# Output projection's norm in blocks of four tokens, LayerNorm and mean in two parts, earlier first loads, key sums on GpSimd, last convolution tap on ScalarE

**Trace summary.** The page is one execution under the profiler, slowest core; times in us unless marked ns, Lnnn a source line. Parts: engine busy times, 40 slices in busy tenths (PEclk is TensorE's granted clock), DMA queues, the critical chain, the costliest instruction groups (busy, mean ns, idle before and its releaser), DMA issues. The chain is left out here.

```text
span 1589.2 us, 12623 instructions
## 1 busy us (share of the span) xinstructions
PE 1275.8 (80%) x4244; PEld 747.0 (47%) x4244; DVE 1231.9 (78%) x1980; ACT 425.5 (27%) x645; POOL 142.9 (9%) x64
## 2 busy tenths in 40 slices
PE   2980777733988769498599999899988695999997
PEld 1540333322545446245366666565544363666664
DVE  4799999998999976869989999977999866330111
ACT  2443101000001133453533232230011343432332
POOL 0000112110212200000001111101212100000000
PEclk9995899976999889789799999999999897999999
DMA  4000011010211121300023222303111100623221
GB/s 159 1 7 0 40 53 44 36 53 0 93 53 40 40 111 54 113 0 7 14 95 97 98 94 67 106 33 126 53 53 40 53 1 6 217 75 124 80 80 66
DMA packets 52112, 98.69 MB, mean 62 GB/s; under 512 B 4689, under 2 KB 40018, under 8 KB 50898
## 3 DMA queue, kind: packets, MB, share of 16 engines
q1 hardware_dynamic: 52050, 97.91, 17.5%
HBM read 75.87 MB, written 22.02 MB: 62 GB/s over the span
## 5 line engine op out<-in xcount | busy, mean ns | idle before, releaser
L635 PE MATMUL ps<-kz 128*128 128x256 f32 x1024 | 243.8, 381 | 14.2 <-ACT kz L836 12.5
L621 PE MATMUL ps<-kz 128*128 128x512 f32 x512 | 245.4, 603 | 6.2 <-DVE coef L1026 4.1
L635 PEld LDWEIGHTS ps<-kz 128*128 128x128 f32 x1024 | 195.2, 191 | 96.8 <-issue 60.7
L527 PE MATMUL ps<-wshare,uT 128*128 128x512 f32 x512 | 230.1, 603 | 0.0
L836 ACT ACTIVATE kz<-ps,small 128x512 f32<-128x512 f32 x128 | 87.6, 686 | 303.5 <-PE ps L621 303.2
L458 PE MATMUL ps<-wshare,xnT 128*128 128x512 f32 x256 | 119.1, 609 | 56.1 <-ACT ps L699 56.1
L527 PEld LDWEIGHTS ps<-wshare,uT 128*128 128x128 f32 x512 | 96.7, 194 | 110.4 <-issue 110.4
L621 PEld LDWEIGHTS ps<-kz 128*128 128x128 f32 x512 | 99.2, 194 | 84.6 <-issue 74.5
L890 POOL TENSOR_TENSOR work<-work 128x1024 f32<-128x1024 f32 x28 | 66.8, 2387 | 710.9 <-DVE work L1313 412.4
L768 ACT ACTIVATE kz<-ps 128x512 f32<-128x512 f32 x32 | 19.1, 597 | 358.2 <-PE ps L512 358.2
L1573 DVE TENSOR_TENSOR kz<-ps,b_s 128x256 f32<-128x256 f32 x16 | 6.3, 413 | 135.9 <-PE ps L635 135.9
(11 more groups left out here) (263 smaller groups left out, 1933.1 us busy)
## 6 DMA issues: line engine op xcount, KB each, us to landing
kz<-in_w SPq DMA_DIRECT2D x128, 256.0 KB, 3.0
kap_d<-kz SPq DMA_DIRECT2D x26, 512.0 KB, 2.7
kz<-kap_d SPq DMA_DIRECT2D x26, 512.0 KB, 3.2
uT<-in_x SPq DMA_DIRECT2D x8, 512.0 KB, 5.4
wshare<-in_wq SPq DMA_DIRECT2D x2, 2048.0 KB, 7.8
kz<-in_x SPq DMA_DIRECT2D x2, 2048.0 KB, 7.9
coef<-in_x SPq DMA_DIRECT2D x2, 2048.0 KB, 7.8
wshare<-in_wk SPq DMA_DIRECT2D x2, 1024.0 KB, 11.2
```

Of the source, the lines that this page charges most:

```text
L527: t = mm(ps[:, 2 * (j % 2) + c, :], uT3[:, k, j * P:(j + 1) * P], wq_s[:, k, c, :], start=(k == 0), stop=(k == KI - 1))
L621: t = mm(ps[:, 4 + i % 2, :], w1_r[r][:, k, (f % 2) * P:(f % 2 + 1) * P], x2T[:, k, n * 512:(n + 1) * 512], start=(k == 0), stop=(k == KM ...
L635: t = mm(ps[:, 6 + q // 2, (q % 2) * DM:(q % 2 + 1) * DM], hbuf(i)[:, q * P:(q + 1) * P], w2_r[r][:, f % 2, :], start=(f == 0 and q % 2 == ...
```

**Starting point.**

| what | before |
|---|---|
| time, median of 3 runs (lowest to highest) | 1590.58 us (1589.28 to 1590.63) |
| the profiled execution's own time | 1591.3 us |
| its span | 1589.2 us |
| mean granted TensorE clock, share of full | 0.922 |
| busy: PE, DVE, ACT, POOL | 1275.8, 1231.9, 425.5, 142.9 us |

**Reference program.**

```python
xn   = rmsnorm(layernorm(x)) * rms_w
z, K, V = split(xn @ in_proj_W.T + in_proj_b)
u    = silu(causal_conv4(V, conv_w) + conv_b)      # 4 taps per channel
# decays, rotations, gates of 32 heads from u; then over time, per channel:
Sr   = rotate(S)                                   # 2 x 2 per token and head
S    = Sr + beta * (v - sum(k * Sr)) * k
y    = group_norm(sum(Q * S)) * silu(z) + D * u
x1   = x + layernorm(layernorm(x) + y @ out_W.T)   # first residual sum
x2   = layernorm(x1)
ex, w = top2(softmax)(mean(x2, tokens) @ Wr)       # one choice per batch
out  = x1 + layernorm(sum_e w_e * (gelu(x2 @ W1_e + b1_e) @ W2_e + b2_e))
```

**Patch.** Five things:

- The engines start after two loads (identity, column constants) instead of nine; the other seven are waited for later, and ScalarE's fixed steps on `dtc_s` come after the values.
- Last tap of the convolution: ScalarE evicts each block of values twice, once scaled by the tap and with a bias into `uT`, once as before; VectorE adds the other three taps.
- In pass 1 of batch 0 VectorE multiplies the key two steps ahead, GpSimd makes its sum, and TensorE's products of the keys go one step ahead of the state's updates.
- The first LayerNorm and the residual sum go by blocks of four tokens, between the gates, with a square root for each block on ScalarE.
- The second LayerNorm goes in a part of twelve tokens and one of four, and the mean's products start after the first part.

Declarations of semaphores and some changed counts of waits are left out:

```diff
...
@@ -328,8 +334,8 @@
...
             load_x(0)
-            load(ident[:], ident_d[:])
-            load(col[:], cols[:])
+            sp.dma_start(ident[:], ident_d[:]).then_inc(first_loaded, 16)
+            sp.dma_start(col[:], cols[:]).then_inc(first_loaded, 16)
             load_wa(0)
@@ -430,6 +436,7 @@
...
             def head_projections(b):
+                pe.wait_ge(consts_loaded, 16 * 7)
                 for j in range(L):
@@ -472,9 +479,16 @@
...
                         token_u(b, i, L - 1 - i)
-                        key(b, i)
-                        if b == 0:
-                            update(i - 1)
+                        if b > 0:
+                            key(b, i)
+                        else:
+                            if i == 1:
+                                key(b, 1)
+                                update(0)
+                            if i + 1 < L:
+                                key(b, i + 1)
+                            if i >= 2:
+                                update(i - 1)
                     elif b > 0:
@@ -527,7 +541,7 @@
...
                     t.then_inc(kq_ready, 1)
-                    if j == 0:
+                    if j == (1 if b == 0 else 0):
                         turn_starts(b)
@@ -576,8 +590,9 @@
...
                 pe.wait_ge(o_used, b * L + L)
-                pe.wait_ge(ln_ready, b * 2 + 2)
                 for j in range(L):
+                    if j % 12 == 0:
+                        pe.wait_ge(ln_ready, b * 2 + 1 + j // 12)
                     mm(ps[0:1, 4, 0:DM], rs2[:, j:j + 1], x1_tok[:, j], start=(j == 0), stop=(j == L - 1))
@@ -644,7 +659,7 @@
...
-            pe.wait_ge(consts_loaded, 16 * 9)
+            pe.wait_ge(first_loaded, 16 * 2)
             pe.wait_ge(const_ready, 1)
...
@@ -702,6 +717,10 @@
...
                     act.wait_ge(v_ready, b * NV + i + 1)
+                    if b == 0 and i == 0:
+                        act.wait_ge(tap_ready, 1)
+                    af(uT3[:, g, n * 512:(n + 1) * 512], ps[:, i % 4, :], ACT.Identity,
+                       scale=col[:, C_CW + 4 * g + 3:C_CW + 4 * g + 4], bias=tapb[:, g:g + 1])
                     af(vbuf[g][:, 3 + 4 * n:7 + 4 * n, :],
@@ -716,6 +735,9 @@
...
                         silu_u(0)
+                if b == 0:
+                    act.wait_ge(consts_loaded, 16 * 7)
+                    fixed_steps()
                 key_bias(b, 0)
@@ -792,18 +814,43 @@
...
                 act.wait_ge(gn_ready, b + 1)
-                for i in range(NV):
+                def yn(i):
                     n, g = i // KI, i % KI
-                    yn = y_tok[:, 4 * n:4 * n + 4, g * P:(g + 1) * P]
-                    af(yn, yn, ACT.Identity, scale=gA[:, g:g + 1], bias=gB[:, g:g + 1]).then_inc(yn_ready, 1)
-                    if 4 <= i + 2 < NV:
-                        silu(b, i + 2)
-                root(b, 4, t1, mv[:, :, 1], eps5)
-                act.wait_ge(ln_ready, b * 2 + 1)
-                for j in range(L):
-                    af(r_tok[:, j], r_tok[:, j], ACT.Identity, scale=rs2[:, j:j + 1], bias=nb[:, j:j + 1]
-                       ).then_inc(rn_ready, 1)
-                root(b, 5, t1, mv[:, :, 1], eps5)
+                    y = y_tok[:, 4 * n:4 * n + 4, g * P:(g + 1) * P]
+                    af(y, y, ACT.Identity, scale=gA[:, g:g + 1], bias=gB[:, g:g + 1]).then_inc(yn_ready, 1)
+
+                def block_root(k, r):
+                    act.wait_ge(na_vec, b * 6 + k)
+                    af(t1[:, r], mv[:, r, 1], ACT.Sqrt, bias=eps5).then_inc(na_act, 1)
+
+                def normed(n):
+                    block_root(n + 1, slice(4 * n, 4 * n + 4))
+                    act.wait_ge(la_ready, b * NCH + n + 1)
+                    for j in range(4 * n, 4 * n + 4):
+                        af(r_tok[:, j], r_tok[:, j], ACT.Identity, scale=rs2[:, j:j + 1], bias=nb[:, j:j + 1]
+                           ).then_inc(rn_ready, 1)
+
+                yn(0)
+                yn(1)
+                for i in (2, 3, 4, 5):
+                    yn(i)
+                    silu(b, i + 2)
+                yn(6)
+                yn(7)
+                for n in (2, 3):
+                    normed(n - 2)
+                    silu(b, 4 * n)
+                    silu(b, 4 * n + 1)
+                    yn(4 * n)
+                    silu(b, 4 * n + 2)
+                    yn(4 * n + 1)
+                    silu(b, 4 * n + 3)
+                    yn(4 * n + 2)
+                    yn(4 * n + 3)
+                normed(2)
+                normed(3)
+                block_root(5, slice(0, 12))
+                block_root(6, slice(12, L))
                 for j in range(L):
@@ -854,9 +901,8 @@
...
-            act.wait_ge(consts_loaded, 16 * 9)
             act.wait_ge(const_ready, 1)
-            fixed_steps()
+            act.wait_ge(first_loaded, 16 * 2)
             for b in range(B):
@@ -880,6 +926,7 @@
...
             Z = tmp[:, 3072:4096].rearrange("p (a n) -> p a n", a=2)
+            R = wshare[:, 0:2048].rearrange("p (a i n) -> p a i n", a=2, i=2)
             for b in range(B):
@@ -888,6 +935,11 @@
...
                     nc.gpsimd.tensor_tensor(PSt[:, :, 2], PSt[:, :, 2], Z, ALU.add).then_inc(sum_ready, 1)
+                    if b == 0 and i + 2 < L:
+                        pool.wait_ge(kq_used, i + 3)
+                        if i + 2 >= KR1:
+                            pool.wait_ge(k_stored[(i + 2) % KR1], k_stored_count(b, i + 2 - KR1))
+                        nc.gpsimd.tensor_tensor(k1(i + 2), R[:, :, 0], R[:, :, 1], ALU.add).then_inc(k_ready, 1)
                 if b > 0:
@@ -946,14 +998,6 @@
...
-            def inverse_std(b, k, seen):
-
-                moments(seen).then_inc(st_vec, 1)
-                dve.wait_ge(st_vec, b * 5 + k)
-                dve.wait_ge(st_act, b * 6 + k)
-                link(v.reciprocal(rs2, t1))
-                stt(nb, mv[:, :, 0], -1.0, rs2, MUL, MUL).then_inc(ln_ready, 1)
-
             def x_stats(b):
@@ -961,17 +1005,17 @@
...
             def normed_x(b):
-                dve.wait_ge(st_vec, b * 5 + 1)
-                dve.wait_ge(st_act, b * 6 + 1)
+                dve.wait_ge(st_vec, b * 3 + 1)
+                dve.wait_ge(st_act, b * 4 + 1)
                 link(v.reciprocal(rs1, t1))
...
                 tt(t0, t0, mv[:, :, 1], MUL).then_inc(st_vec, 1)
-                dve.wait_ge(st_vec, b * 5 + 2)
-                dve.wait_ge(st_act, b * 6 + 2)
+                dve.wait_ge(st_vec, b * 3 + 2)
+                dve.wait_ge(st_act, b * 4 + 2)
                 link(v.reciprocal(t2, t1))
                 link(tt(t2, t2, rs1, MUL))
-                dve.wait_ge(consts_loaded, 16 * 9)
+                dve.wait_ge(first_loaded, 16 * 2)
                 for j in range(L + 2):
@@ -980,9 +1024,12 @@
...
                 link(stt(nb1, mv[:, :, 0], -1.0, rs1, MUL, MUL))
+                if b == 0:
+                    link(tt(tapb, col[:, C_CW + 3:C_CW + 16:4], col[:, C_BV:C_BV + 4], MUL))
+                    tt(tapb, tapb, col[:, C_CB:C_CB + 4], ADD).then_inc(tap_ready, 1)
             def convolution(b):
-
+                dve.wait_ge(consts_loaded, 16 * 7)
                 def coeff(g, k):
@@ -993,8 +1040,7 @@
...
                     dve.wait_ge(v_done, b * NV + 2 * g + 2)
-                    after(mark(v.tensor_copy(vbuf[g][:, 0:3, 1:P], vbuf[g][:, L:L + 3, 0:P - 1])))
-                    t = mark(tsc(acc(0, g), vbuf[g][:, 3:7, :], coeff(g, 3), col[:, C_CB + g:C_CB + g + 1], MUL, ADD))
+                    t = mark(v.tensor_copy(vbuf[g][:, 0:3, 1:P], vbuf[g][:, L:L + 3, 0:P - 1]))
                     for k in (2, 1, 0):
@@ -1004,8 +1050,7 @@
...
                     dve.wait_ge(v_done, b * NV + (min(n + 2, NCH)) * KI)
-                    done = [mark(tsc(acc(n, g), vbuf[g][:, 3 + 4 * n:7 + 4 * n, :], coeff(g, 3),
-                                     col[:, C_CB + g:C_CB + g + 1], MUL, ADD)) for g in range(KI)]
+                    done = [n_chain[0]] * KI
                     if n >= 2:
...
@@ -1311,6 +1355,10 @@
...
                     tt(X, M, kb, MUL).then_inc(x_ready, 1)
+                    if b == 0 and i == 1:
+                        rotate(2, 0)
+                        rotate(2, 1)
+                        rotated(2)
                     if more:
@@ -1328,9 +1376,9 @@
...
                     if b == 0 and more:
-                        rotate(i + 1, 0)
-                        rotate(i + 1, 1)
-                        rotated(i + 1)
+                        if i + 2 < L:
+                            rotate(i + 2, 0)
+                            rotate(i + 2, 1)
                     elif b == 0:
...
@@ -1483,13 +1531,11 @@
...
                     tt(r_tok[:, j], r_tok[:, j], ps[:, 4 + j % 4, 0:DM], ADD).then_inc(o_used, 1)
-                    if j > 0:
+                    if j > 4 * n:
                         dve.wait_ge(o_used, b * L + j)
                         seen = stats(j - 1, r_tok[:, j - 1])
```

(85 more changed lines are left out.)

**Forecast.** The prediction took the kernel as bound stage by stage, mostly by VectorE's order: start 13.5, taps 7, pass 1 13 and norms 9.6 sum to 43 us off 1590.6, giving 1547 us, between 1539 and 1557.

**Outcome.**

| what | before | after |
|---|---|---|
| time, median of 4 runs (lowest to highest) | 1589.93 us (1588.99 to 1590.63) | 1549.98 us (1549.7 to 1550.2) |
| the profiled execution's own time; its span | 1591.3; 1589.2 us | 1550.11; 1548.3 us |
| mean granted TensorE clock | 0.922 | 0.929 |

What follows compares the result with a forecast made beforehand.

Steps and rivals of the forecast that it cites:

- Pass 1: Pass 1 of batch 0: GpSimd makes the key's sum two steps ahead, thirteen steps lose 1.3 us each, 17 us, taken as 13.
- The start: Start of the kernel: with two loads waited for instead of nine, the square root follows the statistics at once, 13.5 us.
- Taps: Convolution: twelve last taps a batch leave VectorE, 5.6 us, less some 2 us for ScalarE's second eviction; net 3.5 us a batch.
- That ceiling: Pass 1 of batch 0: TensorE's state update at the lower clock, 5.40 us, limits some steps, so 13 us instead of 17.
- The norms: LayerNorms by blocks: 5.4 us less behind the last output tile, table loads against it; net 4.8 us a batch, 9.6 us.
- may hold the last gate block up by about 0.5 us: Between the gates: ScalarE's table loads for the block roots may delay the last gate block by about 0.5 us.
- The part of the work behind the last output tile: Norms, last output tile to the mean: eight tokens left behind it instead of sixteen, 5.4 us less.
- The rival that was named: ScalarE's roots and doubled evictions stall TensorE each block, lower clock spreads over pass 1: 1596 us; chance of slower 0.02.

**Why the prediction was right.**

The prediction gave 1547 us, between 1539 and 1557; the kernel takes 1549.98 us, where it took 1589.93 before. The main cause is work and waiting that left VectorE's order. Pass 1 of batch 0 gains 14.4 us and the earlier start 12.45 us. With the key's sum put back on VectorE alone the kernel takes 1564.29 us (ratio to before 0.9854 instead of 0.9749), with all nine loads waited for again 1561.53 us (0.9832).

- **The start, 13.5 us forecast, 12.45 measured.** The statistics were done at 11.2 us and the root waited for loads of constants that it doesn't need. The forecast let the root follow at once. Its table load, 1.28 us, stood directly ahead of it in the old kernel (at 23.54) and still does (at 11.09); that is the missing 1 us.
- **Taps, 3.5 us a batch forecast, 4.0 and 4.25 net measured.** The first block only waits for its values, which come a little later by the second eviction; the others are VectorE's own pace. Batch 1 gained 5.89 us up to the heads (the decays, rotations and gates made from `u`) and gave 1.64 back at their end. There eight products of the experts took 3.65 us on TensorE at 0.54 of its clock, where they took 1.99 us at 1.00 before, so the first keys came later and VectorE waited 6.57 us for them instead of 4.91. In all four kernels in which these eight took 3.46 to 3.67 us the 1.6 us were lost; in the three altered ones in which they took 1.99 to 2.00 nothing was. Going by the traces, taking the tap back to VectorE costs 7.4 us.
- **Pass 1, 13 us forecast, 14.4 measured, by another split.** The forecast took thirteen steps to lose 1.3 us each and held back 4 us for steps in which TensorE's update at the lower clock (5.40 us) would set the pace. That ceiling did not come: the updates take 3.70 us in all twelve steps at 9.72 us. Why the clock held is open. TensorE's gap ahead of each update fell from 1.94 to 0.43 us, but with the key's sum put back on VectorE the gap was 1.74 us and the updates took 3.70 us as well. In the old kernel six of the fourteen updates took 5.40 us, and every step took 11.24 us all the same. Twelve steps lost 1.52 us each (18.2 us), more than the sum's 1.3 us, as the wait ahead of the product went as well. The first step takes 3.4 us more and the last 0.4 us more, which the forecast had left out. With the sum on VectorE, still two steps ahead, a step takes 11.04 us.
- **Not forecast: 2.9 us in pass 2 of batch 0.** TensorE now makes the second token's queries before it waits for the chunks' starts, and VectorE's wait for them, 3.39 us, is gone. With that order alone undone the first step takes 12.25 us instead of 10.37, so 1.9 us are the order's; the rest was TensorE's pace in the old run (13.66 us for the step, with 8.69 us for the 16 products of these queries and not 7.27).
- **The norms, 4.8 us a batch forecast, 0.4 and 3.2 measured: the term that was mis-sized.** The step that failed is that the table loads "may hold the last gate block up by about 0.5 us". The part of the work behind the last output tile was sized well: 6.37 us won in each batch, for a forecast of 5.4. But TensorE waits 2.98 us ahead of the last four output tiles in each batch, and in batch 0 it then ran at 0.50 of its clock, so the 32 products took 10.12 us and not 7.14. ScalarE does a block's root, the norm of four tokens and a table load of 1.28 us ahead of the SiLU of the next gates, and the delay adds up over two blocks. What the clock adds behind the wait varies: in the four altered kernels that keep these norms and their table loads, the output stage loses 2.7 to 6.1 us a batch. With the roots replaced by a function that needs no other table, one block followed the other after 14.32 us instead of 15.76, the wait fell to 0.12 us, the clock stayed at 1.00, the stage won 6.2 us in each batch, and the kernel took 1541.48 us (ratio 0.9714). VectorE's order was the same in that kernel. With the norms as before, the two output stages won nothing over the old kernel and the time was 1553.9 us (0.9791).

That the total came within 3 us of the forecast is luck in part. The norms brought 6 us less than forecast and the start 1 us less; pass 1 brought 1.4 us more, the taps 1.2 us more, and pass 2 of batch 0 brought 2.9 us that nobody had counted. The rival that was named, roots and doubled evictions that stall TensorE at each block and bring the lower clock into pass 1, came true only in small: one stall of 2.98 us a batch at the output tiles, and no lower clock in the twelve steps.

The Trainium skill's page "ScalarE: Activation LUTs", section "Table sets: the hidden batching unit", says that cheap functions such as identity are in every set while the square root anchors one of its own. By that, a root between functions of another set costs two switches. The trace agrees: a table load stands ahead of each group of roots and of each group of SiLUs, none ahead of Identity. Its section "What ACT_TABLE_LOAD costs" gives about 1.28 us for the load and about as much again for a drain. The traces here show the 1.28 us and no drain: the norm ahead of the load ends at 1264.96, the load runs from 1264.97 to 1266.25, and the SiLU starts at 1266.26. The measurement decides here.

GpSimd's sum beside VectorE cost nothing: VectorE's big product took 2.28 us beside it and 2.29 us in the kernel before. The Trainium skill's page "SBUF — State Buffer", section "SBUF: two separate sides", says that a GpSimd operation that reads SBUF and a VectorE operation with two inputs in SBUF lock each other out. In pass 1 of batch 0 the sum (222.66 to 225.02) ran beside products that read one input from PSUM and ended 0.23 us before VectorE's addition of two SBUF tiles at 225.25. None of the thirteen sums of that pass met the lock. Pass 2 of batch 0 of the kernel after does meet it, with GpSimd's sum of the queries:

```profile
381.52 0.68 DVE L1493 TENSOR_TENSOR wshare<-wshare,work 128x512 f32<-128x512 f32 x1
...
388.80 2.35 POOL L953 TENSOR_TENSOR kz<-work 128x1024 f32<-128x1024 f32 x1 [8.34 <-DVE work L1483]
...
390.50 1.20 DVE L1487 TENSOR_TENSOR work<-work 128x512 f32<-128x512 f32 x1
```

An operation of this size with two SBUF inputs takes 0.68 us while GpSimd is idle (at 381.52). The one at 390.50 starts 0.65 us before GpSimd's sum ends at 391.15, takes 1.20 us and ends 0.55 us behind it. The trace agrees with the page there. That the key's sum was free hangs on its place in the step, with 0.23 us to spare.

**What to carry to other kernels.**

When work is taken out of the tail by doing it in blocks earlier, ask what each block puts ahead of the next block's inputs on every engine, and count the table switches of ScalarE there: here a 1.28 us load in each of two blocks grew into a 2.98 us wait of TensorE, with a lower clock behind it in one batch of two. A wait for all loads at the top of each engine's program is worth splitting by what each engine first reads; here it passed whole to the end. A sum of 1.2 us in a serial step of an engine is worth moving to an idle one if it can be made steps ahead; look then for what the added lead costs in the first step, and for what the other engine does at the same time.

**What the runs showed of the hardware.**

- A gap of 2.98 us in TensorE's work was followed by a clock of 0.50 over the next 5 us in batch 0, and by 1.00 over the next 7 us in batch 1 of the same execution. Of the ten gaps of 2.96 to 2.99 us at this place, in the changed kernel and in the four altered ones that keep its norms and table loads, six were followed by slower products (32 in 8.55 to 10.17 us) and four were not (7.14 to 7.15 us). In the three kernels with no such gap (at most 0.12 us) all six sets of 32 took 7.14 us.
- The same kernel before took 1589.93, 1586.4 and 1587.54 us (medians) in the three sets of runs, the latter two on different chips: 0.2% apart, as much as a change of 3 us; only ratios taken on one chip, or stages of the traces, tell such parts apart.
- GpSimd adds two 128x1024 tiles in 2.36 us where VectorE takes 1.22 to 1.23 us; off the serial step this was no loss.
- GpSimd and VectorE do hold each other up elsewhere: beside GpSimd's sum of two SBUF tiles, a VectorE operation on two SBUF tiles took 1.20 us instead of 0.68, and at the end of pass 1 of batch 1 one took 4.32 us instead of 2.28 (at 971.45) and GpSimd's sum 3.33 instead of 2.36. The kernel before has the same pair there.
